# Two similarity layers: another order of blocks, lookahead of two, squares on ScalarE, and last sums by column halves

## What was changed

The blocks of query groups 0 and 1 against keys of groups 0 to 3 come first, query by query: before the order began (0,0) (1,0) (1,1) (2,0) (2,1) (3,0) (3,1), now it begins (0,0) (1,0) (2,0) (3,0) (1,1) (2,1) (3,1). The rest of the order stays. The transfers of queries 1 to 3 are issued ahead of all transfers of upper keys and queries. Similarities run two blocks ahead. Every square but that of step 0 moves from VectorE to ScalarE. The last turned sums and the last direct sums of a layer, which go to the same group, are both computed for columns 0 to 255 and then for columns 256 to 511, the first half in a bank of its own, and VectorE adds and takes statistics of each half when it is summed.

```diff
@@ blocks_in_order
         inner = [(a, q) for a in own for q in own if q <= a]
-        inner.sort(key=lambda block: (g > 0 and block[0] == block[1], block[1]))
-        order += inner + [(a, q) for a in range(g + COLUMNS, GROUPS) for q in own]
+        if g:
+            inner.sort(key=lambda block: block[0] == block[1])
+            order += inner + [(a, q) for a in range(g + COLUMNS, GROUPS) for q in own]
+        else:
+            order += [(a, q) for q in own for a in range(q, CHUNKS)]
+            order += [(a, q) for a in range(CHUNKS, GROUPS) for q in own]
     return order
...
-AHEAD = 3
+AHEAD = 2
...
 def squared_by_dve(step):
-    return not is_turned(step)
+    return step == 0
...
+LAST_TO = ("y", GROUPS - 1)
+LAST_BANKS = (Y_BANKS[(GROUPS - 1) % len(Y_BANKS)], PAIRS[0])
@@ SyncE
             for layer in range(LAYERS):
+                for i in range(1, CHUNKS):
+                    own = chunk(i)
+                    sp.wait_ge(lo_ready[0], layer * CHUNKS + i + 1)
+                    sp.dma_start(XR[C:HC, own], XS[0:C, own]).then_inc(queries_moved[i], 16)
+                    sp.dma_start(XR[0:C, own], XS[C:HC, own]).then_inc(queries_moved[i], 16)
                 for i in range(CHUNKS):
-                    own, cols = chunk(i), chunk(CHUNKS + i)
+                    cols = chunk(CHUNKS + i)
                     sp.wait_ge(hi_ready[1], layer * CHUNKS + i + 1)
                     sp.dma_start(XS[0:C, cols], XR[C:HC, cols]).then_inc(keys_moved[i], 16)
-                    if i >= 1:
-                        sp.wait_ge(lo_ready[0], layer * CHUNKS + i + 1)
-                        sp.dma_start(XR[C:HC, own], XS[0:C, own]).then_inc(queries_moved[i], 16)
-                        sp.dma_start(XR[0:C, own], XS[C:HC, own]).then_inc(queries_moved[i], 16)
                     sp.wait_ge(lo_ready[1], layer * CHUNKS + i + 1)
                     sp.dma_start(XR[0:C, cols], XS[C:HC, cols]).then_inc(queries_moved[CHUNKS + i], 16)
@@ VectorE
-                def add_to_image(group, bank, freed, part):
+                def add_to_image(group, bank, freed, part, within=slice(0, BANK)):
...
+                def add_last_halves():
+                    for n, within in enumerate(WITHIN_HALVES):
+                        if n == 0:
+                            dve.wait_ge(last_half_summed, layer + 1)
+                        else:
+                            wait_summed(dve, layer, LAST_TO)
+                        for part in range(2):
+                            add_to_image(GROUPS - 1, LAST_BANKS[n], y_used if n else None, part, within)
+                        dve.wait_ge(x_added, added)
+                        ins = statistics(CHUNKS - 1 + n)
+                    return ins
...
                     if squared_by_dve(step):
                         whole_square(step)
-                    else:
+                    if is_turned(step):
                         turn_quads(step)
...
                         group = group_of(to)
+                        if to == LAST_TO:
+                            link(add_last_halves())
+                            continue
...
-                link(statistics(CHUNKS))
@@ TensorE
+                def last_sums():
+
+                    turned_step, step = STEPS - 1 - TURN_LAG, STEPS - 1
+                    n, at = nth_turned(layer, turned_step), layer * STEPS + step
+                    wait_turned(pe, n)
+                    wait_bank("turned", turned_step, LAST_TO)
+                    wait_squared(pe, layer, step)
+                    pe.wait_ge(relu_done, (layer + 1) * STEPS * 2)
+                    tiles = BANK // HALVES // 128
+                    for half_bank, (bank, cols) in enumerate(zip(LAST_BANKS, WITHIN_HALVES)):
+                        for jj in range(STEP_TILES):
+                            half, tile = values_of(BLOCKS[turned_step][1], jj)
+                            keys = Pt[n % TURN_SLOTS].rearrange(
+                                "p (q j k r) -> p j k q r", q=QUADS, j=STEP_TILES, r=QUAD)[:, jj]
+                            ins = mm(PS[half_of(jj % 2), bank, cols].rearrange("p (k q r) -> p k q r", q=QUADS, r=QUAD),
+                                     TW[:, half, tile, :], keys[:, half_bank * tiles:(half_bank + 1) * tiles],
+                                     start=(jj < 2), stop=False)
+                        if half_bank:
+                            ins.then_inc(turned_used, 1)
+                        for jj in range(STEP_TILES):
+                            half, tile = values_of(BLOCKS[step][0], jj)
+                            ins = mm(PS[half_of(jj % 2), bank, cols], TW[:, half, tile, :],
+                                     Pp[at % P_SLOTS][:, jj * BANK + cols.start:jj * BANK + cols.stop], start=False,
+                                     stop=(jj >= STEP_TILES - 2))
+                        ins.then_inc(pv_done if half_bank else last_half_summed, 1)
+
-                for step in range(STEPS + TURN_LAG):
+                for step in range(STEPS - 1):
                     for similar in range(0 if step == 0 else step + AHEAD, min(step + AHEAD + 1, STEPS)):
                         similarities(similar)
                     if is_turned(step - TURN_LAG):
                         turned_sums(step - TURN_LAG)
-                    if step < STEPS:
-                        weighted_sums(step)
+                    weighted_sums(step)
+                last_sums()
```

More of the change, by code:

```diff
@@ L319, in build @@
                              "x_added", "y_used", "z_used"))
+        last_half_summed = sem("last_half_summed")
         turned = [sem(f"turned{i}") for i in range(TURN_SLOTS)]
@@ L724, in whole_square @@
                     nc.vector.tensor_tensor(Pp[at % P_SLOTS], relu, relu, ALU.mult).then_inc(whole_ready, 1)
-                def add_to_image(group, bank, freed, part):
+                def add_to_image(group, bank, freed, part, within=slice(0, BANK)):
                     nonlocal added
-                    rows, cols = half_of(group // CHUNKS), chunk(group % CHUNKS)
+                    first = group % CHUNKS * BANK
+                    rows, cols = half_of(group // CHUNKS), slice(first + within.start, first + within.stop)
                     dve.wait_ge(x_added, added)
                     ins = nc.vector.scalar_tensor_tensor(
-                        out=X[rows, cols], in0=PS[part * C:(part + 1) * C, bank, :],
+                        out=X[rows, cols], in0=PS[part * C:(part + 1) * C, bank, within],
                         scalar=y_unscale[rows, layer:layer + 1], in1=X[rows, cols], op0=ALU.mult, op1=ALU.add)
@@ L735, in add_to_image @@
                     added += 1
-                    if part:
+                    if part and freed is not None:
                         dve.wait_ge(x_added, added)
@@ L771, in _ @@
                             dve.wait_ge(x_added, added)
-                            ins = statistics(group - CHUNKS)
-                link(statistics(CHUNKS))
+                            statistics(group - CHUNKS)
             group_norm(LAYERS + 2)
```

## The program it belongs to

```python
x = x + conv3x3(gn(x))               # context channels and centre, with bias
for W in (L1_W, L2_W):               # the two similarity layers
    v   = gn(x).reshape(B, 4096, 64) # group norm over pairs of channels
    t   = v @ W
    vn  = v * rsqrt(max(sum(v * v, -1), 1e-12))
    sim = relu(vn @ vn.T) ** 2       # 4096 x 4096, symmetric
    x   = x + (sim @ t).reshape(x.shape)
x = x + gated_causal_conv(gn(x))     # W_in, 4 taps, silu gates, W_out
```

## The kernel as it stood

| what | value |
|---|---|
| time, median of 3 runs | 462.37 us (461.34 to 463.06) |
| time of the profiled execution | 461.75 us |
| its span on the slowest core | 459.6 us (457.2 to 459.6 over the cores) |
| mean granted TensorE clock of the cores | 0.970 to 0.981 |
| TensorE busy | 433.4 us, 94% |
| VectorE busy | 380.9 us, 83% |
| ScalarE busy | 271.7 us, 59% |
| VectorE squares, line 724 | 16, 37.8 us, 2385 ns each |
| ScalarE squares, line 520 | 56, 107.1 us, 1913 ns each |
| VectorE transposes, line 713 | 56, 224.7 us, 4043 ns each |
| additions to the image, line 731 | 80, 60.1 us, 751 ns each |
| transfers of turned quads, line 391 | 224, 4.7 us from issue to landing (median) |

### Its profile

One profiled execution on the slowest core, in us unless ns is written; L12 is line 12 of the kernel. 1 busy time (PEld: TensorE's weight loads), 2 busy tenths in 40 slices (PEclk: granted clock), 3 DMA queues, 4 the chain that ended last, 5 costly groups with the idle time before them and its releaser, 6 DMA issues.

```text
span 459.6 us, 5463 instructions; the slowest of 8 cores (457.2 to 459.6 us)
## 1 busy us (share of the span) xinstructions
PE 433.4 (94%) x2072; PEld 169.8 (37%) x2072; DVE 380.9 (83%) x307; ACT 271.7 (59%) x262; POOL 32.0 (7%) x38
## 2 busy tenths in 40 slices
PE   7988789999999999999899699999999999999896
PEld 6476223333333333333267223333333333333253
DVE  3778399988899998879978398988898898889975
ACT  1427587677647875477036597666737876478024
POOL 4203600000000000000002700000000000000000
PEclk8899799999999999999999799999999999999989
DMA  8400259898852888548600348988862888638700
GB/s 204 130 1 13 69 102 217 229 211 189 194 141 40 233 212 205 136 100 206 152 1 6 75 98 216 222 205 190 197 156 44 212 212 214 143 76 213 171 1 23
DMA packets 37433, 65.00 MB, mean 141 GB/s; under 512 B 4832, under 2 KB 7200, under 8 KB 37408
## 3 DMA queue, kind: packets, MB, share of 16 engines
q1 hardware_dynamic: 37408, 64.66, 59.3%
HBM read 3.83 MB, written 0.26 MB: 9 GB/s over the span
## 4 chain that ended last, share of the span: by engine, by line
PE 73%; DVE 12%; DMA 4%; ACT 4%; issue 3%; POOL 2%; SPq 2%; DVEq 0%; ACTq 0%
PE PS L993 22%; PE PS L1011 20%; PE PS L962 12%; PE PS L963 10%; DVE Pq L713 6%; DVE X L731 3%; PE PS L848 3%; DMA turned_P<-Pq 2%; PE PS L889 2%; PE PS L812 2%; ACT P L520 2%; DMA X<-in_x_dram 1%; POOL XR L431 1%; SPq L391 1%; ACT R L511 1%
## 5 line engine op out<-in xcount | busy, mean ns | idle before, releaser
L713 DVE STREAM_TRANSPOSE Pq<-P 128x2048 f32<-128x2048 f32 x56 | 224.7, 4043 | 34.6 <-ACT P L520 30.3
L511 ACT ACTIVATE R<-PS 128x1024 f32<-128x1024 f32 x144 | 140.2, 1024 | 109.7 <-PE PS L963 104.0
L993 PE MATMUL PS<-P,TW 128*64 128x512 f32 x576 | 138.5, 602 | 5.1 <-DVE P L724 5.1
L962 PE MATMUL PS<-XS 128*128 128x512 f16 x288 | 112.6, 391 | 9.4 <-DMA XR<-XS 7.8
L963 PE MATMUL PS<-XR,XS 128*128 128x512 f16 x288 | 111.7, 388 | 0.0
L1011 PE MATMUL PS<-turned_P,TW 128*64 128x512 f32 x448 | 109.9, 612 | 1.7 <-DMA turned_P<-Pq 1.7
L520 ACT ACTIVATE P<-R 128x2048 f32<-128x2048 f32 x56 | 107.1, 1913 | 0.0
L731 DVE SCALAR_TENSOR_TENSOR X<-PS,y_unscale,X 64x512 f32<-64x512 f32 x80 | 60.1, 751 | 15.5 <-PE PS L993 7.0
L993 PEld LDWEIGHTS PS<-P,TW 128*64 128x64 f32 x576 | 39.9, 137 | 85.7 <-issue 77.4
L962 PEld LDWEIGHTS PS<-XS 128*128 128x128 f16 x288 | 28.4, 99 | 92.4 <-issue 47.4
L1011 PEld LDWEIGHTS PS<-turned_P,TW 128*64 128x64 f32 x448 | 28.4, 139 | 60.9 <-issue 57.4
(11 more groups left out here) (106 smaller groups left out, 161.4 us busy)
## 6 DMA issues: line engine op xcount, KB each, us to landing
turned_P<-Pq SPq DMA_DIRECT2D x224, 256.0 KB, 4.7
turned_P<-in_strips_dram SPq DMA_DIRECT2D x3, 512.0 KB, 11.4
XR<-XS SPq DMA_DIRECT2D x20, 64.0 KB, 2.0
X<-in_x_dram SPq DMA_DIRECT2D x4, 256.0 KB, 4.2
turned_P<-in_strips_dram SPq DMA_DIRECT2D x1, 640.0 KB, 8.5
XS<-XR SPq DMA_DIRECT2D x8, 64.0 KB, 1.9
out_dram<-X SPq DMA_DIRECT2D x4, 64.0 KB, 2.0
placed<-in_placed_dram SPq DMA_DIRECT2D x1, 224.5 KB, 8.4
```

The lines of the kernel that those rows point to most:

```text
L511: nc.scalar.activation(Rr[at % R_SLOTS][:, e * 2 * BANK:(e + 1) * 2 * BANK], PS[:, bank:bank + 2, :].rearrange("p z n -> p (z n)"), ACT.Re ...
L713: nc.vector.transpose(Pq[n % Q_SLOTS].rearrange("p (b j k r) -> p k j b r", b=QUADS, j=STEP_TILES, k=STEP_TILES), Pp[at % P_SLOTS].rearran ...
L962: mm(PS[:, bank, :], keys, XS[:, queries], start=True, stop=False)
L993: ins = mm(PS[half_of(jj % 2), Y_BANKS[g % len(Y_BANKS)], :], TW[:, half, tile, :], Pp[at % P_SLOTS][:, jj * BANK:(jj + 1) * BANK], start= ...
```

## A guess before measuring

TensorE was taken to bound the kernel mid-layer; 4.4 us lost less 1.9 and 1.2 us gained is 1.3 us per layer, 2.6 us in all: 465.0 us, 8 times in 10 between 459.0 and 469.5.

## Measured

The edit cost 0.69% of the run time.

The changed kernel takes 465.14 us (median of 4 runs, 464.84 to 465.87) against 461.94 us for the kernel before (4 runs), a ratio of 1.0069 with a 95% interval of 1.0044 to 1.0093: slower by 3.2 us, or 0.7%.

What follows compares the result with a forecast made beforehand.

Steps and rivals of the forecast that it cites:

- Middle: Behind two diagonal blocks, a turned block needing 16.4 us gets 14.6 us: waits twice per layer, 4.4 us lost per layer.
- Start: At each layer's start, first transpose about 5.4 us earlier, less 1.8 and 1.7 us: 1.9 us gained per layer.
- the low clock: At each layer's start, the wait for the first turned block probably brings products at 0.61 us instead of 0.38, costing 1.7 us.
- End: At each layer's end, VectorE's squares wait goes, last turned block comes late, halves hide perhaps 1 us: 1.2 us gained together.
- The way to a time not slower: Transfers land some 2 us sooner than at the layer's start, middle waits vanish, both gains stay: about 459 us.
- one block of similarities not yet done: At each layer's start, one block of similarities is not yet done when the transpose can begin: 1.8 us deducted.
- The rivals: For late turned blocks: squares moved to ScalarE delay them, or transfers have become slower; named with the experiments, no chance given.

## Looking back

### Why the prediction was right, and where its terms were off

The prediction was 465.0 us, 2.6 us slower than its 462.37 us; measured were 465.14 us against 461.94 us, 3.2 us slower. The total was right, and so was its leading step: with two blocks ahead, blocks turned behind two diagonal ones come too late for TensorE. But it was this close partly by luck, for the loss in the middle of a layer and the gain at its end were both forecast too small, and the two errors cancelled.

**The main cause** is the lookahead of two blocks. With three put back and all else of the change kept, the kernel took 446.86 us, 18.3 us less; with two ahead as the only edit, the kernel before took 481.79 us in one execution, 20.0 us more than in its own profiled execution. The rest of the change is worth about 15 us (461.94 to 446.86 us), and the shorter lookahead takes more than that away. How the 15 us divide among order, squares and halves was not run part by part.

**Middle: right mechanism, size too small.** A block's turned sums need its square, its transpose and its transfers. The prediction counted 16.4 us for these from the start of the next block's similarities, against the 14.6 us of other work that TensorE has behind two diagonal blocks, and put the wait at 1.8 us, 2.2 with some low clock behind it (TensorE at 1.2 GHz instead of 2.4), twice per layer. The changed kernel showed 16.5 us against 14.65 us, and waits of 2.31 and 2.13 us in the first layer and 1.78 and 1.68 us in the second. What it left out is the next turned block, which behind three of the four waits came late as well and made TensorE wait another 0.4 to 1.0 us; in the longest case one of its transfers took 6.00 us where the median is 4.7, for a reason that is not shown. With low clock behind one of the four waits, 6.8 and 5.2 us were lost in the two layers, not 4.4. A smaller wait of the same kind, 0.5 us per layer behind the diagonal block of the first groups, was not foreseen, though the same sum gives it: behind one diagonal block TensorE has 5.42 x 2 + 3.70 + 1.75 = 16.3 us, just under 16.5.

**Start: right.** Forecast was a gain of 1.9 us per layer, since the new order needs no crossed queries for four blocks; 2.0 and 1.45 us were measured. The first transpose did start 5.4 us sooner, the new wait was 2.62 and 2.91 us (forecast about 3), and the low clock came behind it (sums of 3.43 and 2.94 us instead of 1.94).

**End: too small.** Forecast was a gain of 1.2 us per layer; about 3.4 us were measured. TensorE lost 2.5 and 2.6 us less, since the last turned block kept it waiting only 1.45 and 0.87 us where the wait for a square and the slowed sums behind it had cost 4.0 us; the additions by halves brought 0.85 us more (1.66 us from the last sum to the aggregation instead of 2.51).

**The way to a time not slower** that the prediction named, transfers 2 us quicker in the middle of a layer than at its start, did not happen: the time from transpose to turned sums was 7.6 us there (355.94 to 363.51 us), against the 7.4 us used.

**What the prediction did not see** is how much the lookahead itself cost at the start. It counted one block of similarities not yet done and the low clock, but only as a deduction from a gain. With three blocks ahead the first turned block arrived at the same time of its layer, yet the losses at the start fell from 6.2 and 6.7 to 3.1 and 3.5 us: 6.4 of the 18.7 us that TensorE lost less over both layers. Another 12.0 us were the middle and 1.0 us the first groups; at the ends 0.7 us were lost.

**The rivals fell.** With the diagonal squares back on VectorE and two blocks ahead the kernel took 474.95 us, and TensorE still waited 16.0 us for turned blocks (16.3 in the changed kernel, without the last sums); with three ahead and the squares still on ScalarE, the waits in the middle were gone: ScalarE's load is not the cause. Nor are slower transfers: their median is 4.7 us before, after and with three ahead. With the second diagonal block of groups 2 and 3 moved two blocks later, and the same transfers, the ratio to the kernel before fell from 1.0069 to 1.0008, so the place of the short steps matters. With the pair of groups 4 and 5 moved apart too, the middle losses fell by 3.4 and 4.0 us in the two layers, but the kernel took 469.73 us: TensorE waited 4.67 us for the last turned block of the first layer, now closer behind a diagonal block, and the low clock stretched the last sums from 3.60 to 5.97 us. A wait saved in the middle counts only if its block does not take the time from another turned block.

The Trainium skill, DMA: Bandwidth & Descriptors, section Rules for kernel authors, advises issuing a transfer early, computing, and waiting for it late. The trace agrees: the third block of lookahead leaves the transfers as they are, and cuts TensorE's idle time for turned blocks from 18.6 to 6.6 us.

### What to carry to other kernels

Before shortening a lookahead (how many blocks ahead an engine's program runs), add up the latency of the longest path behind it (here relu, square, transpose and transfer, 16.5 us) and set it against the work left to the bounding engine at its shortest steps, not at the average one: 18.0 us sufficed in full steps, 16.3 us behind one short step fell just short, and 14.65 us behind two fell short by about 2 us. A change of several parts can hold one that eats the gain of all others, so test a depth by itself: one constant hid 18 us here, and with its old value the kernel was 3.2% faster than before instead of 0.7% slower. When a wait is removed by reordering, look whose time the moved block takes next.

### What the hardware showed unexpectedly

The length of a wait alone did not decide whether the clock fell behind it. In the changed kernel (slowest core) the sums behind waits of 2.31, 2.62 and 2.91 us ran slowly, the first of these with a granted clock of 0.59 from 153.3 to 156.4 us, most of it therefore at 1.2 GHz instead of 2.4; behind waits of 1.68, 1.78 and 2.13 us they kept 1.94 us:

```profile
153.38 3.24 PE L1034 MATMUL PS<-turned_P,TW 128*64 128x512 f32 x8 [2.31 <-DMA turned_P<-Pq]
156.40 2.33 PE L1016 MATMUL PS<-P,TW 128*64 128x512 f32 x8
```

But with one pair of diagonal blocks apart, two cores of one execution waited 2.56 us before the first turned sums of the first layer; core 0 was slow behind it, and core 6 kept full speed (there also behind 2.70 us in the second layer). Core 0:

```profile
63.05 3.55 PE L1035 MATMUL PS<-turned_P,TW 128*64 128x512 f32 x8 [2.56 <-DMA turned_P<-Pq]
```

Core 6:

```profile
62.24 1.94 PE L1035 MATMUL PS<-turned_P,TW 128*64 128x512 f32 x8 [2.56 <-DMA turned_P<-Pq]
64.00 1.89 PE L1017 MATMUL PS<-P,TW 128*64 128x512 f32 x8
```

Core 6 ended at 456.4 us and core 0, the slowest, at 462.8 us; sums slowed behind three of its waits (2.56, 2.10 and 3.12 us) make up 5.0 of the 6.4 us between them. Why the clock fell on one core and not on the other is not shown. So waits of two to three microseconds spread the cores, and the slowest sets the time: with three blocks ahead all cores ended between 441.8 and 444.0 us.

At a layer's start VectorE's square of step 0, beside GpSimd's subtraction, took 3.02 us, in both kernels, where the last squares of the kernel before took about 2.3 us. The Trainium skill, SBUF — State Buffer, section SBUF: two separate sides, says that VectorE and GpSimd share a pair of ports: of a VectorE instruction with two inputs in SBUF and a GpSimd instruction that reads SBUF, the one that starts first holds the pair for its whole length, and the other waits. The trace agrees in that both were slow there: GpSimd took 3.09 us beside this square and 1.16 us later, and it ended 1.0 us after the square (49.25 and 48.24 us in the first layer of the changed kernel).
